# Where TensorE does its batch of row maxima within a step: between scores and probability products, or behind them

## The chip, the cores and the metric

The kernel runs on one core of a Trainium2 chip. The metric is the device time of one execution in microseconds (us); the median of several executions counts. Five engines work side by side, each through its own list of instructions in order: PE (TensorE, the matrix multiplier; PEld is its loading of weights), ACT (ScalarE), DVE (VectorE), POOL (GpSimd) and SP (SyncE, which issues transfers here). They wait for one another through counters called semaphores.

## What is computed

One transformer block on 2048 tokens of width 128: attention with 16 heads of 64 over a low-rank key and value path, a layernorm, a mixture of 8 experts with the best two per token, and a second layernorm. The change lies in the attention:

```python
latent_kv = x @ w_kv_down
kv = latent_kv @ w_kv_up
k, v = (kv[..., :HD], kv[..., HD:])
q = (x @ w_q).reshape(Bx, Tx, N_HEAD, HEAD_SIZE)
att = jnp.einsum('bqhd,bkhd->bhqk', q, k) * scale
att = jnp.where(causal, att, -jnp.inf)
att = jax.nn.softmax(att, axis=-1)
y = jnp.einsum('bhqk,bkhd->bqhd', att, v)
return y.reshape(Bx, Tx, HD) @ w_out
```

## The kernel before, in words

Heads are taken in 8 pairs. Numbers that need more than 16 bits of precision are split into a high and a low half, and a product is made of two or three products of halves. One head's scores are cut into 36 **units** (at most 512 wide, one bank of PSUM, the memory that PE writes its results to), so a pair has 72 units and as many **steps**. In step n PE does, in this order:

- `score(n + 1)`: the scores of the next unit, a product of the high halves (L588), for units on the diagonal a mask (L590), and the products that bring in the low halves and the row's maximum (L591). They go to one of two banks, and ACT makes the exponentials from there (L839), in 32 bits, into a ring of six.
- `pv_hi(n - 1)`: the exponentials' high halves times the values, 4 products of 65 columns (L605) and 4 of 64 (L609), fewer for narrow units.
- `pv_lo(n - 2)`: the low halves, which POOL makes from the exponentials (L1310), times the values, 4 products (L619).

The softmax needs each row's maximum before its scores are made, from 16-bit scores that are taken one head ahead of use. These are 40 tiles (`MAXES`) for each head. Four make a **batch** (`BATCH`), and there is one batch in every third step (`FIRST_MAX, APART = 9, 3`: steps 9, 12, ... 36 of one head, 45, 48, ... 72 of the other). A maximum's product (L542) has 64 rows only, so PE does two at a time, one in each half of the array; the four of a batch go to the four **work banks**. DVE reduces each to a column of maxima: L1006 for tiles off the diagonal, L1003, which adds the mask, for the four tiles of 128, 256, 512 and 384 columns on it. Six batches of a head are of the first kind and four of the second (batches at steps 9, 15, 24, 36, and 45, 51, 60, 72).

The work banks serve other items too, in turn (`bank = k % WORK_BANKS` over all items in a fixed order): the queries and keys of the next pair (`qk`, L490 to L492, eight at steps 13, 16, 19, ... 34, each one step behind a batch), the transposed heads (`turn`, L553, four, of which those at steps 49, 55 and 67 stand one step behind a batch), values (`v`, at steps 6, 7, 42 and 43), and the transposes of the maxima (`row`, L548, at steps 20, 40, 56 and 76). As a batch takes all four banks, the item behind it waits in PE's list (`pe.wait_ge(work_free[item.bank], ...)`, L504) until DVE is done with the batch's first maximum, whose bank it takes. A `qk` or `turn` is read by ACT (L829) and then by DVE (L954), which frees its bank for one maximum of the next batch.

PE's and DVE's lists of the first seven pairs' loop (`BODY_STEPS`) are written out; an iteration begins at step 6 and ends with step 5 of the next pair. The last pair (`LAST_STEPS`) has no `qk`, and no batches after step 36. 24 maxima come in the set-up; the other 616 make 154 batches.

Of the kernel before, what the change touches and what calls it, by code (L numbers as in the profile page):

```python
# [154 lines left out]
def groups(row):  # L155

    out = []
    for item in row:
        if item.work[0] == "max" and item.work[4] % BATCH:
            out[-1].append(item)  # L160
        else:
            out.append([item])
    return out
# [5 lines left out]
def is_first(w):  # L169

    return w[-1] == "first"
# [78 lines left out]
def block_kernel(nc, x, w_kv_down, w_kv_up, w_q, w_out, W1, b1, W2, b2, Wg, bg, out):  # L250
    with ExitStack() as ctx:
# [142 lines left out]
        def base(eng, p, per):  # L394

            return p * per if isinstance(p, int) else eng.snap(p * per)
# [90 lines left out]
        def _(pe):  # L487
# [79 lines left out]
            def score(n, p, u):  # L567

                h, c, parts, _ = unit(n)
                dst = score_bank[n % 2]  # L570
                wait(pe, exps, u + (n - 1))
                if n % NU == 0:

                    nxt = n // UB
                    if p + n == 0:
                        pe.wait_ge(for_score_early, FOR_SCORE)
                    else:
                        pe.wait_ge(for_score[h], (p + nxt + 1) * FOR_SCORE)
                    pe.wait_ge(row_in[h], (2 * (p + nxt) + 1) * DMA)
                elif n % NU == MID:  # L580
                    if p + n // NU == 0:
                        pe.wait_ge(for_score[0], FOR_SCORE)
                    pe.wait_ge(row_in[h], (2 * (p + n // UB) + 2) * DMA)
                for kb, j, at in parts:
                    keys = slice(kb * P, (kb + 1) * P)
                    qs = slice(c * CH + j * P, (c + 1) * CH)
                    part = dst[:, at:at + (TPC - j) * P]
                    nc.tensor.matmul(part, ops[h][:, KA, keys], ops[h][:, QA, qs], start=True, stop=False)  # L588
                    if kb >= c * TPC:
                        nc.tensor.matmul(part[:, 0:P], mask_qk[:, CH - P:CH], ident16[:, :], start=False, stop=False)  # L590
                    last = nc.tensor.matmul(part, ops[h][0:KB, KBS, keys], ops[h][0:KB, QB, qs], start=False, stop=True)  # L591
                last.then_inc(scores, 1)

            def pv_hi(n, u, a):

                h, c, parts, _ = unit(n)
                pe.wait_ge(exps, u + (n + 1))
                if opens(n):
                    nth = (h * NCH + c) + (n // UB) * 2 * NCH
                    if nth >= 2:  # L600
                        pe.wait_ge(normed, a + (nth - 1))
                fresh = opens(n)
                tiles = [(kb, j, slice(at + (j - j0) * P, at + (j - j0 + 1) * P)) for kb, j0, at in parts for j in range(j0, TPC)]
                for kb, j, cols in tiles:
                    nc.tensor.matmul(acc_of(c)[:, j, :], hi_of(prob[:, n % RING, cols]), v_ext[h][:, kb, 0:VW],  # L605
                                     start=fresh, stop=False, skip_group_check=True)
                    fresh = False
                for kb, j, cols in tiles:
                    nc.tensor.matmul(acc_of(c)[:, j, 0:HD], hi_of(prob[:, n % RING, cols]), v_ext[h][:, kb, VW:VX],  # L609
                                     start=False, stop=False, skip_group_check=True)  # L610

            def pv_lo(n, l):

                h, c, parts, _ = unit(n)
                on_pool, count = lo_count(n)
                pe.wait_ge((lo_dve, lo_pool)[on_pool], l[on_pool] + count)
                for kb, j0, at in parts:
                    for j in range(j0, TPC):
                        last = nc.tensor.matmul(acc_of(c)[:, j, :], prob_lo[:, n % RING, at + (j - j0) * P:at + (j - j0 + 1) * P],  # L619
                                                v_ext[h][:, kb, 0:VW], start=False, stop=opens(n + 1), skip_group_check=True)  # L620
                last.then_inc(pv_done, 1)

            def steps_of(p, rows, first, end):
                u, a = base(pe, p, UB), base(pe, p, ACCS)
                l = [base(pe, p, LO_ON_POOL.count(on)) for on in (False, True)]
                whole = [base(pe, p, n) for n in BODY_BANK]
                def pair_of(w, n):

                    if is_first(w):
                        return 0  # L630
                    return p + 1 if w[0] == "qk" or (w[0] in ("max", "row") and (w[1] == 0 or n >= UB)) else p

                for i, row in enumerate(rows):
                    n = first + i
                    if n + 1 < end:
                        score(n + 1, p, u)
                    row = groups(row)
                    for item in (item for group in row[:1] for item in group):
                        do_work(whole, item, pair_of(item.work, n))
                    if 0 <= n - PV_LAG < end:  # L640
                        pv_hi(n - PV_LAG, u, a)
                    for item in (item for group in row[1:2] for item in group):
                        do_work(whole, item, pair_of(item.work, n))
                    if 0 <= n - LAG < end:
                        pv_lo(n - LAG, l)
                    for item in (item for group in row[2:] for item in group):
                        do_work(whole, item, pair_of(item.work, n))

            for row in SETUP_STEPS:
                for item in row:  # L650
                    do_work([0] * WORK_BANKS, item, None)
            far = UB + LEAD + 1
            steps_of(0, [[]] + LEAD_STEPS, -1, far)
            for p in range(PAIRS - 1):
                steps_of(p, BODY_STEPS, LEAD, far)
            steps_of(PAIRS - 1, LAST_STEPS, LEAD, UB)


# [699 lines left out]
```

## Time and profile before

| | |
|---|---|
| Time, median of 3 runs | 800.2 us (799.04 to 801.58) |
| The profiled execution's own time | 800.74 us |
| Its span, first to last instruction | 799.0 us |
| PE busy | 770.7 us (96%) |
| POOL busy | 620.8 us (78%) |
| DVE busy | 599.1 us (75%) |
| ACT busy | 469.0 us (59%) |
| Mean granted TensorE clock | 0.985 of 2.4 GHz |

Busy is the time in which an engine has an instruction in hand. Matmuls overlap, so a row's duration (0.38 us for 512 columns) is longer than the distance from its start to the next one's (0.22 us); distances between starts are the ones to add up. The profiled execution's time is 1.7 us over its span, and 0.5 us over the median. From about 49 to 599 us the seven written-out iterations run.

### The profile page before, as it was taken

The numbers are of one execution on the slowest core, as the hardware profiler recorded it, in microseconds if no ns is written. First come the engines' busy times: TensorE is split into PE (matmuls) and PEld (weight loads), VectorE is DVE, ScalarE is ACT, GpSimd is POOL, SyncE is SP. The second block draws the span as 40 slices with busy tenths as digits, with TensorE's granted clock in tenths as the row PEclk, the third lists the DMA queues.
The fourth block names the chain that finished last, engine by engine and source line by source line (L and its number), as shares of the span: only waits on it lengthen the run. The fifth ranks groups of instructions, "written<-read, shape, count | busy, mean of one in ns | idle before, by whom it ended". The sixth has DMA issues, their size and how long they took to land.

```text
span 799.0 us, 27816 instructions
## 1 busy us (share of the span) xinstructions
PE 770.7 (96%) x11373; PEld 506.8 (63%) x11373; DVE 599.1 (75%) x1556; ACT 469.0 (59%) x811; POOL 620.8 (78%) x632
## 2 busy tenths in 40 slices
PE   6899999999999999999999999999999999889996
PEld 2255766566656665666566656665666678767674
DVE  4878787878787878687868786878687733787787
ACT  4346666665666666656666666666656683335552
POOL 6778899889989998999899889988999993123443
PEclk9699999999999999999999999999999999989999
DMA  4620404040404040404041304120423300000000
GB/s 145 134 63 2 95 2 104 2 94 2 104 2 94 4 102 3 94 14 92 2 95 28 78 2 94 42 65 8 88 52 74 104 3 2 2 2 2 15 14 28
DMA packets 18797, 39.02 MB, mean 49 GB/s; under 512 B 2720, under 2 KB 10304, under 8 KB 18560
## 3 DMA queue, kind: packets, MB, share of 16 engines
q1 hardware_dynamic: 16624, 35.68, 20.1%
q8 instruction: 90, 1.47, 0.8%
q10 hardware_dynamic: 2064, 1.70, 0.7%
q14 instruction: 19, 0.16, 0.1%
HBM read 5.53 MB, written 1.05 MB: 8 GB/s over the span
## 4 chain that ended last, share of the span: by engine, by line
PE 74%; issue 11%; POOL 8%; DVE 2%; ACT 0%; POOLq 0%; DVEq 0%; ACTq 0%
PE bank L588 14%; PE bank L591 14%; PE bank L542 10%; PE bank L605 10%; PE bank L619 8%; PE bank L609 8%; POOL prob_lo L1330 4%; POOL prob_lo L1310 4%; PE bank L490 2%; PE bank L492 2%; PE bank L491 2%; PE bank L590 2%; PE bank L553 2%; DVE part_max L1006 1%; PE bank L548 0%
## 5 line engine op out<-in xcount | busy, mean ns | idle before, releaser
L1310 POOL TENSOR_TENSOR prob_lo<-prob 128x512 f16<-128x512 f32 (+1 forms) x576 | 556.8, 996 | 69.2 <-ACT prob L839 66.1
L839 ACT ACTIVATE prob<-bank 128x512 f32<-128x512 f32 (+1 forms) x576 | 329.0, 574 | 225.8 <-PE bank L591 214.6
L1006 DVE TENSOR_REDUCE part_max<-bank 128x1 f32<-128x512 f32 x384 | 238.1, 682 | 49.9 <-PE bank L542 48.2
L588 PE MATMUL bank<-ops 128*128 128x512 f16 (+3 forms) x640 | 222.3, 347 | 0.3 <-ACT prob L839 0.3
L591 PE MATMUL bank<-ops 128*128 128x512 f16 (+3 forms) x640 | 219.2, 348 | 0.0
L605 PEld LDWEIGHTS bank<-v_ext,prob 128*128 128x128 bf16 x2176 | 128.0, 98 | 113.3 <-issue 33.7
L605 PE MATMUL bank<-v_ext,prob 128*128 128x65 f16 x2176 | 162.0, 194 | 0.7 <-ACT prob L839 0.7
L619 PE MATMUL bank<-v_ext,prob_lo 128*128 128x65 f16 x2176 | 160.2, 194 | 1.0 <-POOL prob_lo L1310 1.0
L609 PE MATMUL bank<-v_ext,prob 128*128 128x64 f16 x2176 | 160.2, 193 | 0.0
L1003 DVE CUSTOM_DVE_ANT_0 bank<-bank,wide_max 128x128 f32<-128x128 f32 (+3 forms) x256 | 117.9, 522 | 13.7 <-PE bank L542 12.2
L619 PEld LDWEIGHTS bank<-v_ext,prob_lo 128*128 128x128 f16 x2176 | 104.9, 98 | 1.5 <-POOL prob_lo L1310 1.4
L1330 POOL TENSOR_TENSOR prob_lo<-prob 128x512 f16<-128x512 f32 x32 | 36.9, 1154 | 88.1 <-ACT prob L906 88.1
L609 PEld LDWEIGHTS bank<-v_ext,prob 128*128 128x128 bf16 x2176 | 105.1, 98 | 0.0
L542 PE MATMUL bank<-ops 64*128 64x512 f16 (+1 forms) x320 | 91.7, 357 | 2.0 <-DVE part_max L1006 1.1
L591 PEld LDWEIGHTS bank<-ops 128*128 128x128 f16 x640 | 62.3, 97 | 12.9 <-issue 0.4
L588 PEld LDWEIGHTS bank<-ops 128*128 128x128 f16 x640 | 62.7, 98 | 1.6 <-ACT prob L839 0.8
L906 ACT ACTIVATE prob<-bank,b1T 128x512 f32<-128x512 f32 x64 | 42.6, 687 | 35.4 <-PE bank L492 35.4
L542 PEld LDWEIGHTS bank<-ops 64*128 64x128 f16 x320 | 19.5, 94 | 63.0 <-issue 52.9
L590 PE MATMUL bank<-ident,wide_max 128*128 128x128 f16 x256 | 56.3, 220 | 0.0
L954 DVE SCALAR_TENSOR_TENSOR pair_qk<-bank,pair_qk 128x512 f16<-128x512 f32 x64 | 43.8, 686 | 10.4 <-ACT pair_qk L829 10.2
L490 PE MATMUL bank<-w2T,prob 128*128 128x128 f16 x256 | 45.6, 222 | 3.3 <-DVE ops L1200 2.0
L492 PE MATMUL bank<-w2T,prob_lo 128*128 128x128 f16 x256 | 45.6, 222 | 0.0
(165 smaller groups left out, 1173.7 us busy)
## 6 DMA issues: line engine op xcount, KB each, us to landing
ops<-pair_qk SPq DMA_DIRECT2D x62, 256.0 KB, 4.4
ops<-pair_qk SPq DMA_DIRECT2D x15, 512.0 KB, 4.6
w2T<-pair_qk SPq DMA_DIRECT2D x8, 256.0 KB, 5.7
w1T<-pair_qk SPq DMA_DIRECT2D x7, 256.0 KB, 6.0
w_cur<-w_all ACTq DMA_DIRECT2D x7, 192.0 KB, 4.9
x_sb<-in_L_attn_x_dram SPq DMA_DIRECT2D x4, 256.0 KB, 4.5
oT<-in_L_attn_w_kv_up_dram SPq DMA_DIRECT2D x1, 1024.0 KB, 8.2
ops<-pair_qk SPq DMA_DIRECT2D x8, 128.0 KB, 2.9
```

The source lines that it names most:

```text
L542: last = nc.tensor.matmul(dst[:, 0:n], ops[h][r, QA, t * P:(t + 1) * P], keys[r, g * CH:g * CH + n], start=True, stop=True)
L588: nc.tensor.matmul(part, ops[h][:, KA, keys], ops[h][:, QA, qs], start=True, stop=False)
L590: nc.tensor.matmul(part[:, 0:P], mask_qk[:, CH - P:CH], ident16[:, :], start=False, stop=False)
L591: last = nc.tensor.matmul(part, ops[h][0:KB, KBS, keys], ops[h][0:KB, QB, qs], start=False, stop=True)
L605: nc.tensor.matmul(acc_of(c)[:, j, :], hi_of(prob[:, n % RING, cols]), v_ext[h][:, kb, 0:VW], start=fresh, stop=False, skip_group_check=True)
L609: nc.tensor.matmul(acc_of(c)[:, j, 0:HD], hi_of(prob[:, n % RING, cols]), v_ext[h][:, kb, VW:VX], start=False, stop=False, skip_group_chec ...
L619: last = nc.tensor.matmul(acc_of(c)[:, j, :], prob_lo[:, n % RING, at + (j - j0) * P:at + (j - j0 + 1) * P], v_ext[h][:, kb, 0:VW], start= ...
L839: nc.scalar.activation(prob[:, n % RING, 0:width], score_bank[n % 2][:, 0:width], ACT.Exp).then_inc(exps, 1)
L1003: ins = nc.vector.tensor_tensor_reduce(src[:, 0:n], src[:, 0:n], mask_qk[:, CH - n:CH], 1.0, NEG, ALU.add, ALU.max, accum_out=part_max[:, ...
L1006: ins = nc.vector.tensor_reduce(part_max[:, t, g:g + 1], src[:, 0:n], AX.X, ALU.max)
L1310: nc.gpsimd.tensor_tensor(prob_lo[:, n % RING, 0:width], src, hi_of(src), ALU.subtract).then_inc(lo_pool, 1)
L1330: nc.gpsimd.tensor_tensor(prob_lo[:, i % HID_RING, :], src, hi_of(src), ALU.subtract).then_inc(hid_lo_pool, 1)
```

## The change

The items of a step come as groups; a batch of maxima is one group. PE does the first group before `pv_hi`, the second before `pv_lo` and the rest at the end. The change takes groups of maxima out of that row and puts them at the end; where a step has no other group, the first two places are filled with empty ones.

```diff
                     if n + 1 < end:
                         score(n + 1, p, u)
                     row = groups(row)
+                    row = [g for g in row if g[0].work[0] != "max"], [g for g in row if g[0].work[0] == "max"]
+                    row = (row[0] + [[], []])[:2] + row[0][2:] + row[1]
                     for item in (item for group in row[:1] for item in group):
                         do_work(whole, item, pair_of(item.work, n))
                     if 0 <= n - PV_LAG < end:
```

No instruction is added or taken away, no other engine's list changes, and items keep their banks.

On PE, the first place is steps 12 and 13 of an iteration. L542 is the batch, L588 and L591 behind it are `score(14)`, and L490 is the start of the `qk` item; names in brackets are semaphores waited for, `work_free2` being that of the bank which the batch's first maximum and the `qk` item share. Before:

```order
L542 MATMUL bank<-ops 128x512 [waits work_free2]
L542 MATMUL bank<-w2T,ops 128x512 [waits work_free3]
L542 MATMUL bank<-ops 128x512 [waits work_free0]
L542 MATMUL bank<-w2T,ops 128x512 [waits work_free1]
L605 MATMUL bank<-v_ext,prob 128x65 [waits exps]
L605 MATMUL bank<-v_ext,prob 128x65 x3
L609 MATMUL bank<-v_ext,prob 128x64 x4
L619 MATMUL bank<-v_ext,prob_lo 128x65 [waits lo_pool]
L619 MATMUL bank<-v_ext,prob_lo 128x65 x3
L588 MATMUL bank<-ops 128x512 [waits exps]
L591 MATMUL bank<-ops 128x512
L490 MATMUL bank<-xT,w_cur 128x512 [waits w_loaded,work_free2]
```

Now, on the same engine at the same place:

```order
L605 MATMUL bank<-v_ext,prob 128x65 [waits exps]
L605 MATMUL bank<-v_ext,prob 128x65 x3
L609 MATMUL bank<-v_ext,prob 128x64 x4
L619 MATMUL bank<-v_ext,prob_lo 128x65 [waits lo_pool]
L619 MATMUL bank<-v_ext,prob_lo 128x65 x3
L542 MATMUL bank<-ops 128x512 [waits work_free2]
L542 MATMUL bank<-w2T,ops 128x512 [waits work_free3]
L542 MATMUL bank<-ops 128x512 [waits work_free0]
L542 MATMUL bank<-w2T,ops 128x512 [waits work_free1]
L588 MATMUL bank<-ops 128x512 [waits exps]
L591 MATMUL bank<-ops 128x512
L490 MATMUL bank<-xT,w_cur 128x512 [waits w_loaded,work_free2]
```

The twelve products with the values went from between the batch and the `qk` item to ahead of the batch; only one unit's scores are left between the batch and the item that takes its first bank.

The second place on PE is steps 56 and 57: L548 is the `row` item of step 56, and L542 the batch of step 57, whose third maximum waits for `work_free3`, the bank of the `turn` item two steps back. Before:

```order
L548 MATMUL bank<-ident,wide_max 128x128 [waits max_step,work_free0]
L605 MATMUL bank<-v_ext,prob 128x65 [waits exps]
L605 MATMUL bank<-v_ext,prob 128x65
L609 MATMUL bank<-v_ext,prob 128x64 x2
L619 MATMUL bank<-v_ext,prob_lo 128x65 [waits lo_pool]
L619 MATMUL bank<-v_ext,prob_lo 128x65 x3
L588 MATMUL bank<-ops 128x512 [waits exps]
L591 MATMUL bank<-ops 128x512
L542 MATMUL bank<-ops 128x512 [waits work_free1]
L542 MATMUL bank<-w1T,ops 128x512 [waits work_free2]
L542 MATMUL bank<-ops 128x512 [waits work_free3]
L542 MATMUL bank<-w1T,ops 128x512 [waits work_free0]
```

Now, with the rows of step 56 up to its last but one left out:

```order
L619 MATMUL bank<-v_ext,prob_lo 128x65 x3
L588 MATMUL bank<-ops 128x512 [waits exps]
L591 MATMUL bank<-ops 128x512
L605 MATMUL bank<-v_ext,prob 128x65 [waits exps]
L605 MATMUL bank<-v_ext,prob 128x65 x3
L609 MATMUL bank<-v_ext,prob 128x64 x4
L619 MATMUL bank<-v_ext,prob_lo 128x65 [waits lo_pool]
L619 MATMUL bank<-v_ext,prob_lo 128x65
L542 MATMUL bank<-ops 128x512 [waits work_free1]
L542 MATMUL bank<-w1T,ops 128x512 [waits work_free2]
L542 MATMUL bank<-ops 128x512 [waits work_free3]
L542 MATMUL bank<-w1T,ops 128x512 [waits work_free0]
```

Here the step's ten products with the values went from behind the batch to ahead of it, between the item that takes a bank and the batch that needs it back.

## Rows read from the trace of the kernel before

**Rows 1.** The page: busy time, share of the span and instructions of each engine.
```profile
PE 770.7 (96%) x11373; PEld 506.8 (63%) x11373; DVE 599.1 (75%) x1556; ACT 469.0 (59%) x811; POOL 620.8 (78%) x632
```

**Rows 2.** One iteration's stretch: length; PE, PEld, DVE, ACT, POOL busy; PE clock; DMA.
```profile
205.90:284.50 78.60, 78.60 (x1234) 50.59 (x1233) 61.16 (x152) 50.38 (x89) 69.66 (x73) 1.00 0.25 52
```

**Rows 3.** Chain of work that ended last, 250 to 280 us, share by line.
```profile
by line: PE bank L591 19.8%; PE bank L588 19.8%; PE bank L542 17.3%; PE bank L605 14.0%; PE bank L619 11.4%; PE bank L609 10.8%; PE bank L553 4.4%; PE bank L590 2.2%; PE bank L548 0.4%
```

**Rows 4.** Timeline, PE, steps 11 to 13: start, us, engine, line, out<-in, form, count.
```profile
290.84 0.29 PE L605 MATMUL bank<-v_ext,prob 128*128 128x65 f16 x4
...
291.21 0.38 PE L588 MATMUL bank<-ops 128*128 128x512 f16 x1
291.43 0.38 PE L591 MATMUL bank<-ops 128*128 128x512 f16 x1
291.74 0.39 PE L542 MATMUL bank<-ops 64*128 64x512 f16 x1
...
292.27 0.30 PE L605 MATMUL bank<-v_ext,prob 128*128 128x65 f16 x4
...
292.65 0.38 PE L588 MATMUL bank<-ops 128*128 128x512 f16 x1
...
293.08 0.38 PE L490 MATMUL bank<-xT,w_cur 128*128 128x512 f16 x1
```

**Rows 5.** Timeline, DVE, first reduction of step 12's batch; in brackets, idle time before.
```profile
292.16 0.69 DVE L1006 TENSOR_REDUCE part_max<-bank 128x1 f32<-128x512 f32 x1 [0.57 <-PE bank L542]
```

**Rows 6.** Timeline, PE and PEld, a late `qk` item (step 13, seventh iteration).
```profile
529.24 0.10 PEld L490 LDWEIGHTS bank<-xT,w_cur 128*128 128x128 f16 x1 [0.45 <-DVE part_max L1006]
...
529.26 0.38 PE L490 MATMUL bank<-xT,w_cur 128*128 128x512 f16 x1
```

**Rows 7.** Timeline, DVE and PE: step 18's first reduction, step 19's `qk`.
```profile
299.36 0.69 DVE L1006 TENSOR_REDUCE part_max<-bank 128x1 f32<-128x512 f32 x1 [0.49 <-PE bank L542]
...
300.40 0.38 PE L490 MATMUL bank<-xT,w_cur 128*128 128x512 f16 x1
```

**Rows 8.** Timeline, DVE and PE: end of step 15's first reduction, step 16's `qk`.
```profile
295.90 0.14 DVE L1003 DVE_READ_ACCUMULATOR2_ANT part_max<- 128x1 f32 x1
...
296.70 0.38 PE L490 MATMUL bank<-xT,w_cur 128*128 128x512 f16 x1
```

**Rows 9.** Timeline, PE and DVE, steps 48 to 51: the `turn` item's way to its bank.
```profile
335.88 0.41 DVE L1042 TENSOR_TENSOR heads_out<-bank,recip 128x256 f32<-128x256 f32 x1
...
336.21 0.68 DVE L954 SCALAR_TENSOR_TENSOR oT<-bank,oT 128x512 f16<-128x512 f32 x1
...
336.59 0.38 PE L542 MATMUL bank<-ops 64*128 64x512 f16 x1
336.95 0.33 PE L542 MATMUL bank<-w1T,ops 64*128 64x384 f16 x1
```

**Rows 10.** Timeline, PE and DVE: batches of steps 15 and 21 waiting within themselves.
```profile
295.48 0.38 PE L542 MATMUL bank<-ops 64*128 64x512 f16 x1
295.63 0.33 PE L542 MATMUL bank<-w2T,ops 64*128 64x384 f16 x1
...
302.16 0.28 DVE L1016 TENSOR_SCALAR max_rows<-bank 8x128 f16<-8x128 f32 x1 [0.31 <-PE bank L548]
...
302.73 0.39 PE L542 MATMUL bank<-ops 64*128 64x512 f16 x1
...
303.09 0.39 PE L542 MATMUL bank<-ops 64*128 64x512 f16 x1
```

**Rows 11.** Timeline, PE, the set-up: a change of rows in use behind a short product.
```profile
23.52 0.19 PE L492 MATMUL bank<-w_cur,latT 128*128 128x64 f16 x1
23.64 0.23 PE L542 MATMUL bank<-ops 64*128 64x128 f16 x1
```

**Rows 12.** Timeline, ACT and POOL: the exponentials that step 12 uses.
```profile
290.31 0.60 ACT L839 ACTIVATE prob<-bank 128x512 f32<-128x512 f32 x1 [0.56 <-PE bank L591]
...
290.02 1.04 POOL L1310 TENSOR_TENSOR prob_lo<-prob 128x512 f16<-128x512 f32 x1
```

## The prediction

> **What bounds the kernel now.** I read the page's engine lines first. PE is busy 96% of the span, no other engine over 78% [rows 1]. A busy PE need not be a full one, so I looked next at one iteration of the written-out loop by stretches: 78.6 us long, PE busy throughout at a granted clock of 1.00 (2.4 GHz), POOL for 69.7 us, DVE for 61.2 us [rows 2]. Then the chain of work that ended last: from 250 to 280 us each piece of it is a PE product [rows 3]. So what PE gains or loses in the seven iterations moves the end one for one, and every wait that PE takes in is paid. Last came the timelines of the steps with a batch, on PE, DVE and the weight loads, since the change can only move who waits for whom there.
>
> **What the change does.** It adds and removes no instruction. In each step with a batch the products with the values (up to 12) go ahead of the four maxima. These steps issue no transfer, and no queue is passed. I cost it in four parts.
>
> **1. The item behind the batch comes sooner than its bank.** Take steps 12 and 13 [rows 4]. The batch starts at 291.74 and the `qk` item, which needs the bank of the batch's first maximum, at 293.08, that is 1.34 us later. DVE begins that maximum at 292.16 and ends it at 292.85 [rows 5], 1.11 us behind the batch's start; it had been idle for 0.57 us before, so it started as soon as the product was there, and will do so 1.11 us behind the batch wherever that stands. A bank is taken 0.06 us after the DVE instruction that frees it ends: 336.89 to 336.95 for a `turn`'s bank [rows 9]. So the item could have started 1.17 us behind the batch; 0.17 us are in hand. The change takes the products with the values out of this stretch, 292.27 to 292.65, 0.38 us [rows 4]. The item then arrives 0.96 us behind the batch and waits 0.21 us. Queued behind it on PE are the step's products with the values and the next scores, for which ACT and then POOL wait, so nothing covers it.
>
> Nine items of an iteration stand so behind a batch off the diagonal. At steps 13, 28, 31, 49 and 67 the stretch is like this one. At 19, 22, 34 and 55 more stands in it (masked scores, or a batch that waits within itself). For step 19: bank ready at 299.36 + 0.69 + 0.06 = 300.11, item at 300.40 less 0.38 = 300.02 [rows 7]; it waits 0.09 us. For the items behind a batch on the diagonal (16 and 25) DVE's first reduction is of 128 columns only and ends at 296.04, and the item, at 296.70 less 0.38 = 296.32, still finds its bank free [rows 8]. Per iteration 5 x 0.21 + 4 x 0.09 = 1.41 us, in seven iterations **9.9 us lost**. The last pair has no such item.
>
> That the wait costs no more than its length is taken from a late `qk` of this trace: its weight load starts at 529.24, its product at 529.26 [rows 6]. By the Trainium skill, page "TensorE: Matmul & The Clock Gate", section "LDWEIGHTS (loading the stationary operand)", a load takes its columns divided by 1.2 in ns, which I estimate at 107 ns for 128; paid in full at each of the 63 waits it would add 6.7 us. The rows show 0.02 us, and they decide.
>
> **2. Waits that shrink.** Today four batches of an iteration wait within themselves for the bank of a `qk` or `turn`. At step 51 the fourth maximum starts 0.36 us behind the third [rows 9], where 0.05 would do (the two streams that end there differ by 128 columns at 2.4 GHz): 0.31 lost. At step 15 it is 0.15 less 0.05 = 0.10; at step 21 the second half starts 0.36 behind the first in place of 0.22, 0.14 lost [rows 10]; step 57 is like 21. At 51 and 15 DVE works without a break from one batch to the release (no idle time is shown ahead of either of the last two instructions at 51 [rows 9]), so the release moves with the batch before, by 0.38 us. The batch that waits moves by 0.38 too, and by the new wait of the item in between, 0.21. So 0.21 of the 0.31 at step 51 is not a new loss but one taken earlier, and the 0.10 at step 15 goes too. At 21 and 57 DVE waits 0.31 us for the `row` item before it frees the bank [rows 10]; that item moves by the 0.09 of its `qk` or `turn` and no more, so the bank is free before the batch, now 0.47 us later, asks. Per iteration 0.21 + 0.10 + 2 x 0.14 = 0.59, **4.1 us won back**.
>
> **3. Going in and out of the batch.** From a score product of 512 columns to the batch takes 0.31 us in place of 0.22 [rows 4]: 0.09 us are lost as PE goes from 128 rows to 64. Behind a short product of 64 columns (0.03 us at 2.4 GHz) the same change took 0.12 us, again 0.09 lost [rows 11]. There is one change in and one out either way, so this costs nothing. A block of products with the values takes 0.37 us behind scores and 0.38 behind a batch [rows 4]. The change sets them behind scores everywhere: 0.01 us in some 150 batches, **1.5 us won** (0 to 3, as the rows are rounded to 0.01).
>
> **4. The products with the values, now earlier.** They come forward by the batch and its way in and out, 292.27 less 291.65, about 0.62 us. In step 12 the exponentials of unit 11 are there at 290.91 and the low halves of unit 10 at 291.06 [rows 12]; the products would start at 291.65 and 291.89. Cover is left, 0.7 us or more, and the part costs nothing. If POOL were that late, PE would wait for it in each batch. What POOL gets to do is set by the scores, which stay where they are in a step.
>
> **Sum.** 9.9 - 4.1 - 1.5 = +4.3 us on the profiled execution's 800.74 us (span 799.0 and 1.7 around it): 805.0. That execution lies 0.5 us over the median of the three runs, 800.2, so the forecast for the median is **804.5 us**. About 0.3% (2.4 us) is what a measurement of this kernel can tell from no change.
>
> **The rivals.**
> *The waits only replace others.* If DVE timed the other seven items' steps as it does step 51, each new wait would be one taken earlier. Then parts 1 and 2 cancel and only part 3 is left: 800.2 - 1.5 = 798.7, or with half of them cancelled 802. For it: DVE is busy for 61 of 78.6 us. Against: it is idle for 0.49 to 0.57 us ahead of the batches shown [rows 5, 7].
> *Each wait costs more than its length,* because the item's weights can't be brought in while the scores run. With 0.03 us or the whole 0.10 of the load's own row [rows 6] at 63 waits, 806.4 to 810.8. Against it stand the 0.02 us from load to product there, which is a single case.
> *Faster.* The mechanism is at the nine items: should DVE have the first maximum done within 0.90 us of the batch's start in place of 1.11, because the 0.42 us from product to reduction shrink when PE goes on to scores and not to short products, no item waits. What is left are the gains at steps 21 and 57, 7 x 0.28 = 2.0, and part 3's 1.5: 796.7. It would take half of that 0.42 away; nothing in the rows does.
> *The clock falls.* PE would stop briefly at nine places an iteration that had none. In the trace it stops at four (0.10 to 0.31 us) and the granted clock of the stretch stays 1.00 [rows 2]. A fall to 1.2 GHz for 10 us in each iteration would cost 7 x 5 = 35 us: 840. By the Trainium skill, page "TensorE: Matmul & The Clock Gate", section "A second HAM failure mode: psum-queue depth-cycling", a product loop that cycles through PSUM banks and idles briefly between its groups can swing between the two levels; in this trace such stops have not done it.
>
> **How the numbers follow.** Forecast 0.62 (its own range 802 to 807: 0.03 us more or less at each of 63 waits is 1.9 us, and part 3's bounds), waits replaced 0.17, waits dearer 0.10, faster 0.08, clock 0.03. The range of 800 to 808.5 us leaves out the faster case, the clock, the lower half of the replaced waits and the upper of the dearer ones, some 0.2 in all. Slower by over 0.3% (over 802.6): 0.57 of the forecast, the dearer waits and the clock, 0.70. Within 0.3%: the rest of the forecast and the replaced waits, 0.22. Faster: 0.08.
>
> **What would show it.** PE's first `qk` product (L490) and first `turn` product (L553) start 1.17 us behind their batch at the five places and show idle time put down to the reductions (L1006); at 16 and 25 they show none. The batches of 15, 21 and 57 no longer wait, that of 51 waits 0.10 us. An iteration is 79.2 us long in place of 78.6, the last pair's length is unchanged. No product of L605 or L619 waits longer than before. I am wrong if DVE's reductions start sooner or later behind the batch than 0.42 us, if idle time turns up at L605 or L619, or if the waits of 51 stay as long.

## The result, and the profile after

The changed kernel takes **807.15 us** (median of 6 runs, 806.63 to 808.97) beside 799.88 us of the kernel before on the same chip: a ratio of 1.0082, 95% interval 1.0067 to 1.0097, so 5.4 to 7.8 us slower. Forecast were 804.5 us, 4.3 us slower. The direction and the place were right, the size was too small by 2 to 3 us (the medians differ by 7.3 us, the ratio stands for 6.6).

The page of the profiled execution, engine line, answers to [rows 1]:

```profile
PE 774.1 (96%) x11373; PEld 518.7 (64%) x11373; DVE 595.8 (74%) x1556; ACT 470.6 (58%) x811; POOL 621.4 (77%) x632
```

Every engine has the instructions it had, and none is nearer to its limit. The span grew from 799.0 to 804.9 us. To see where, take the same product in two neighbouring iterations. In the timeline of PE, the `qk` product of step 13, first in the kernel before, then in the changed one:

```profile
136.02 0.38 PE L490 MATMUL bank<-xT,w_cur 128*128 128x512 f16 x1
...
214.55 0.38 PE L490 MATMUL bank<-xT,w_cur 128*128 128x512 f16 x1
```

```profile
138.07 0.39 PE L490 MATMUL bank<-xT,w_cur 128*128 128x512 f16 x1
...
217.53 0.39 PE L490 MATMUL bank<-xT,w_cur 128*128 128x512 f16 x1
```

An iteration went from 78.53 to 79.46 us, +0.93; seven make 6.5 us, or 6.7 with the two single waits of 0.4 to 0.5 us that the iterations of either kernel hold. The iterations begin 0.9 us later. Most of that stands in the set-up, ahead of every batch that the change moves: its first `qk` product starts at 11.61 in place of 10.94 us (in the experiments between 10.84 and 12.04). Behind the iterations, 1.7 us are missing. The last pair takes as long as before, and behind it the change moves nothing; the windows (length; PE, PEld, DVE, ACT, POOL busy; PE clock; DMA) show a granted clock of 0.97 there in the kernel before and 1.00 now. First before, then after:

```profile
593.00:799.00 206.00, 190.62 (x2682) 142.89 (x2679) 140.87 (x427) 102.57 (x173) 107.58 (x106) 0.97 0.11 29
```

```profile
135.21:214.68 79.47, 79.30 (x1235) 52.20 (x1232) 60.85 (x153) 50.54 (x89) 69.59 (x73) 1.00 0.24 50
...
601.00:804.00 203.00, 188.12 (x2673) 142.21 (x2668) 139.50 (x427) 102.45 (x173) 107.95 (x105) 1.00 0.11 29
```

So the profiled executions differ by 0.9 + 6.7 - 1.7 = 5.9 us, and the iterations are the part that the change explains. Inside an iteration the clock stayed at 1.00 (2.4 GHz), as it was in [rows 2]; PE's new stops did not lower it.

Now the first place of the change, steps 12 and 13 of the iteration that [rows 4, 5] show. Timeline of PE, its weight loads and DVE in the changed kernel; in brackets, idle time before and what ended it (line numbers of DVE and ACT are 2 higher than before):

```profile
296.23 0.39 PE L542 MATMUL bank<-ops 64*128 64x512 f16 x1
...
296.66 0.69 DVE L1008 TENSOR_REDUCE part_max<-bank 128x1 f32<-128x512 f32 x1 [0.93 <-PE bank L542]
...
296.77 0.10 PEld L588 LDWEIGHTS bank<-ops 128*128 128x128 f16 x1 [0.42 <-ACT prob L841]
296.77 0.39 PE L588 MATMUL bank<-ops 128*128 128x512 f16 x1
...
297.00 0.38 PE L591 MATMUL bank<-ops 128*128 128x512 f16 x1
297.40 0.10 PEld L490 LDWEIGHTS bank<-xT,w_cur 128*128 128x128 f16 x1 [0.52 <-DVE part_max L1008]
297.41 0.39 PE L490 MATMUL bank<-xT,w_cur 128*128 128x512 f16 x1
```

Read it from the DVE row. The reduction starts 0.43 us behind its batch, ends at 297.35, and 0.06 us later the `qk` item starts: 1.18 us behind the batch, where 1.17 were worked out. PE was through with the scores at 297.22 (297.00 and the 0.22 that a stream of 512 columns takes), so it stood 0.19 us. The page's rows hide this stop: a row of 0.38 us overlaps the next start, so PE's idle time shows nothing. It stands with the weight load, as 0.52 us put down to DVE's reduction.

Steps 15 and 16, 18 and 19, 21 and 22 in the timeline of PE (answering to [rows 7, 8, 10]):

```profile
300.12 0.23 PE L542 MATMUL bank<-ops 64*128 64x128 f16 x1
...
300.72 0.38 PE L591 MATMUL bank<-ops 128*128 128x512 f16 x1
300.94 0.38 PE L490 MATMUL bank<-xT,w_cur 128*128 128x512 f16 x1
...
303.53 0.39 PE L542 MATMUL bank<-ops 64*128 64x512 f16 x1
...
304.57 0.22 PE L591 MATMUL bank<-ops 128*128 128x128 f16 x1
304.70 0.39 PE L490 MATMUL bank<-xT,w_cur 128*128 128x512 f16 x1
...
307.35 0.39 PE L542 MATMUL bank<-ops 64*128 64x512 f16 x1
...
307.57 0.38 PE L542 MATMUL bank<-ops 64*128 64x512 f16 x1
...
308.52 0.39 PE L490 MATMUL bank<-xT,w_cur 128*128 128x512 f16 x1
```

At step 16 the item follows the scores at 0.22 us: no wait, as forecast for the batches on the diagonal. At 19 it starts 1.17 us behind the batch; the scores of 128 columns before it took 0.05, so it waits 0.08. At 21 the second half of the batch follows the first at 0.22 where it took 0.36: that wait is gone. But just for this the item of step 22 comes earlier, and waits 0.19 us and not 0.09.

Step 51 on DVE and PE (answering to [rows 9]):

```profile
341.54 0.68 DVE L956 SCALAR_TENSOR_TENSOR oT<-bank,oT 128x512 f16<-128x512 f32 x1
...
342.16 0.38 PE L542 MATMUL bank<-ops 64*128 64x512 f16 x1
342.27 0.33 PE L542 MATMUL bank<-w1T,ops 64*128 64x384 f16 x1
```

The fourth maximum follows the third at 0.11 us in place of 0.36. The waits, read this way in each iteration, agree from iteration to iteration within 0.01 us.

### The profile page after: what moved, and what is told of

The parts are those of the page before. It is cut to its first block, busy times and chain, and to the rows that moved or that the text cites. A ratio compares the mean times of both kernels' runs of the same rounds, so it can differ in the third digit from the quotient of the medians.

```text
span 804.9 us, 27816 instructions
## 1 busy us (share of the span) xinstructions
PE 774.1 (96%) x11373; PEld 518.7 (64%) x11373; DVE 595.8 (74%) x1556; ACT 470.6 (58%) x811; POOL 621.4 (77%) x632
## 4 chain that ended last, share of the span: by engine, by line
PE 74%; issue 11%; POOL 8%; DVE 2%; ACT 0%; POOLq 0%; DVEq 0%; ACTq 0%
PE bank L588 16%; PE bank L591 14%; PE bank L542 9%; PE bank L605 8%; PE bank L609 8%; PE bank L619 8%; POOL prob_lo L1332 4%; POOL prob_lo L1312 4%; PE bank L490 3%; PE bank L492 2%; PE bank L491 2%; PE bank L553 2%; PE bank L590 2%; DVE part_max L1008 1%; PE bank L548 0%
## 5 line engine op out<-in xcount | busy, mean ns | idle before, releaser
L588 PE MATMUL bank<-ops 128*128 128x512 f16 (+3 forms) x640 | 224.0, 350 | 0.4 <-ACT prob L841 0.4
L591 PE MATMUL bank<-ops 128*128 128x512 f16 (+3 forms) x640 | 219.3, 348 | 0.0
L605 PEld LDWEIGHTS bank<-v_ext,prob 128*128 128x128 bf16 x2176 | 139.9, 98 | 91.2 <-ACT prob L841 1.4
L605 PE MATMUL bank<-v_ext,prob 128*128 128x65 f16 x2176 | 160.4, 194 | 0.8 <-ACT prob L841 0.7
L619 PE MATMUL bank<-v_ext,prob_lo 128*128 128x65 f16 x2176 | 160.1, 194 | 1.0 <-POOL prob_lo L1312 1.0
L619 PEld LDWEIGHTS bank<-v_ext,prob_lo 128*128 128x128 f16 x2176 | 105.0, 98 | 1.5 <-POOL prob_lo L1312 1.4
L609 PEld LDWEIGHTS bank<-v_ext,prob 128*128 128x128 bf16 x2176 | 105.2, 98 | 0.1
L588 PEld LDWEIGHTS bank<-ops 128*128 128x128 f16 x640 | 62.2, 97 | 54.1 <-ACT prob L841 48.8
L542 PE MATMUL bank<-ops 64*128 64x512 f16 (+1 forms) x320 | 89.5, 356 | 2.0 <-DVE part_max L1008 1.1
L591 PEld LDWEIGHTS bank<-ops 128*128 128x128 f16 x640 | 62.5, 98 | 12.9 <-issue 0.4
L831 ACT ACTIVATE pair_qk<-bank 128x512 f16<-128x512 f32 x64 | 38.3, 598 | 16.8 <-PE bank L492 13.2
L490 PE MATMUL bank<-w2T,prob 128*128 128x128 f16 x256 | 44.5, 219 | 3.1 <-DVE ops L1202 2.4
L1202 DVE SCALAR_TENSOR_TENSOR ops<-bank,w_all,ops 128x128 f32<-128x128 f32 x128 | 36.1, 344 | 12.1 <-PE bank L492 11.9
```

What stands on the lines that cost most here:

```text
L542: last = nc.tensor.matmul(dst[:, 0:n], ops[h][r, QA, t * P:(t + 1) * P], keys[r, g * CH:g * CH + n], start=True, stop=True)
```

## Experiments

Two theories were held against each other. **Banks late**: the loss is PE waiting at the nine items whose bank DVE has not yet freed, less the waits inside batches that shrink. **Order itself**: the new order costs something at each of an iteration's 20 batches, by its changes between products of 64 and 128 rows or its weight loads, wherever the items stand. Ratios are those to the kernel before on the same chip, with 95% intervals. Line numbers behind an edit move by the rows that it adds.

### Which batches are moved

In each of these the new row of the diff stands under a condition on the step. First, all batches but the nine ahead of a late item go last:

```diff
                     row = groups(row)
+                    if n not in (12, 18, 21, 27, 30, 33, 48, 54, 66):
+                        row = [g for g in row if g[0].work[0] != "max"], [g for g in row if g[0].work[0] == "max"]
+                        row = (row[0] + [[], []])[:2] + row[0][2:] + row[1]
```

> The batches of the nine steps that a qk or turn item follows (12, 18, 21, 27, 30, 33, 48, 54, 66) stand in their old place, all others stay last. Theory BANK (the item behind a batch waits for DVE's first reduction): no wait at L490 or L553 any more, and the batches of 15, 51 and 57 are relieved of the 0.09, 0.29 and 0.15 us that they waited within themselves, while 21 keeps its 0.14; 7 x 0.53 = 3.7 us faster than the kernel before, ratio 0.995. Theory ORDER (the cost lies in a batch standing last as such: the way in and out of it, or the products with the values ahead of it, whatever DVE does): 11 of an iteration's 20 batches still stand last, so 11/20 of the 6.5 us: ratio 1.0045.

Measured: 799.49 us, ratio **0.9971** (0.9957 to 0.9986). In the timeline of PE, the `qk` product of step 13 in two iterations, and the last two maxima of the batch of step 51 in a later one:

```profile
136.52 0.38 PE L490 MATMUL bank<-xT,w_cur 128*128 128x512 f16 x1
...
214.56 0.38 PE L490 MATMUL bank<-xT,w_cur 128*128 128x512 f16 x1
...
336.93 0.38 PE L542 MATMUL bank<-ops 64*128 64x512 f16 x1
336.99 0.32 PE L542 MATMUL bank<-w1T,ops 64*128 64x384 f16 x1
```

An iteration takes 78.04 us, 0.49 less than before: no item waits, and step 51 keeps nothing of its 0.31. Forecast were 0.53; the batch of step 66, which stayed, now waits 0.07 us within itself. Eleven moved batches make the kernel faster; the loss belongs to the other nine. Next, those nine alone:

```diff
+                    if n in (12, 18, 21, 27, 30, 33, 48, 54, 66):
```

> Only the batches of steps 12, 18, 21, 27, 30, 33, 48, 54 and 66 go last; those of 15, 51 and 57 and all others stay between scores and high products. Banks late (what the changed kernel's trace suggests): the waits at the nine items come back, 1.38 us an iteration, and the second products behind them 0.2; step 21 is relieved of 0.15; DVE's release at 15, 51 and 57 moves with the batch before while the batch that needs the bank does not, so their waits grow by 0.14 to 0.18 each, 0.47 in all. Together 1.9 us in each of 7 iterations, 13 us, ratio 1.0165 (1.012 to 1.019): worse than the whole change. Order itself (each batch moved costs its share, wherever it stands): 9 of 20 batches, 0.45 of 6.5 us, ratio 1.0037.

Measured: 816.73 us, ratio **1.0182** (1.0160 to 1.0204). Timeline of PE, step 13 of two iterations and step 51:

```profile
139.01 0.39 PE L490 MATMUL bank<-xT,w_cur 128*128 128x512 f16 x1
...
219.56 0.39 PE L490 MATMUL bank<-xT,w_cur 128*128 128x512 f16 x1
...
344.76 0.38 PE L542 MATMUL bank<-ops 64*128 64x512 f16 x1
345.24 0.33 PE L542 MATMUL bank<-w1T,ops 64*128 64x384 f16 x1
```

80.55 us, 2.02 more than before, with fewer moves than the whole change: order itself would have it cheaper. The nine items wait 1.38 us, as in the changed kernel, and DVE, released later, now holds up the batches that did not move: 0.48 us at step 51 in place of 0.36, and 0.16, 0.14, 0.04 and 0.08 more at 15, 36, 57 and 69. Steps 36 and 69 were not in the list of places.

Then those that should matter to nobody, and the three whose waits shrink. The list of the first has ten steps, but 39 and 42 hold no batch, so eight batches move, and not the ten of the forecast:

```diff
+                    if n in (9, 24, 36, 39, 42, 45, 60, 63, 69, 72):
```

> Only the ten batches go last whose item, if one stands behind them, is not late and which wait for no item (steps 9, 24, 36, 39, 42, 45, 60, 63, 69, 72). Banks late: nothing waits more or less, the way in and out costs the same; 0.03 us an iteration either way, ratio 1.000 (0.9985 to 1.0015). Order itself: 10 of 20 batches moved cost half of 6.5 us, ratio 1.004.

Measured: 802.70 us, ratio 1.0022 (1.0005 to 1.0038). With eight batches order itself would cost 8/20 of 6.5 us, ratio 1.003, so the time lies between the two forecasts and decides little. The iteration decides: order itself would add 8/20 of 0.93, nearly 0.4 us, to it, and the profile shows 0.06 us more in an undisturbed one, with a new wait of 0.07 at step 66 in it. Seven make 0.4 us; that the other 1.3 us of the median are in no iteration that the trace shows, I leave open.

```diff
+                    if n in (15, 51, 57):
```

> Only the batches of steps 15, 51 and 57 go last. Banks late: their waits of 0.14, 0.35 and 0.15 us shrink to the 0.05 of two streams of different length or to none, 0.53 us in each of 7 iterations, and no item behind them waits: 3.7 us faster, ratio 0.9954 (0.994 to 0.997), at least as good as the version with eleven batches last (0.9971). Order itself: 3 of 20 batches moved cost 1 us, ratio 1.0012.

Measured: 799.13 us, ratio **0.9962** (0.9948 to 0.9976). The waits at 15, 51 and 57 are gone, but an iteration fell to 78.15 us only, 0.38 less and not 0.53. The timeline of DVE and PE at step 60 shows why:

```profile
424.71 0.68 DVE L1009 TENSOR_REDUCE part_max<-bank 128x1 f32<-128x512 f32 x1
...
425.22 0.38 PE L542 MATMUL bank<-ops 64*128 64x512 f16 x1
...
425.45 0.33 PE L542 MATMUL bank<-w1T,ops 64*128 64x384 f16 x1
```

The fourth maximum now starts 0.23 us behind the third, and 0.06 us behind the end of the reduction of batch 57 that frees its bank (424.71 + 0.68 = 425.39): DVE is later since batch 57 is, and batch 60 stands where it stood. So that one was moved too:

```diff
+                    if n in (15, 51, 57, 60):
```

> The batches of steps 15, 51, 57 and 60 go last. In the version with three of them (0.9962) the profile shows the fourth maximum of step 60 waiting: it starts 0.223 us behind the third in place of 0.057, since DVE's release there moved with batch 57 and batch 60 did not. Banks late: with batch 60 moved too that wait of 0.166 us goes, an iteration falls from 78.15 to 77.99 us, 1.1 us in seven, ratio 0.9948 (0.993 to 0.996). Order itself: 4 of 20 batches moved, a fourth one more, so slower than with three: 0.9966 or more.

Measured: **797.69 us, ratio 0.9946** (0.9926 to 0.9965), the lowest of all versions, though its interval overlaps that of the version with three. Timeline of PE, step 13 of two iterations and step 60:

```profile
137.50 0.38 PE L490 MATMUL bank<-xT,w_cur 128*128 128x512 f16 x1
...
215.47 0.38 PE L490 MATMUL bank<-xT,w_cur 128*128 128x512 f16 x1
...
424.72 0.38 PE L542 MATMUL bank<-ops 64*128 64x512 f16 x1
424.78 0.32 PE L542 MATMUL bank<-w1T,ops 64*128 64x384 f16 x1
```

77.97 us an iteration, where 77.99 were expected; the fourth maximum follows at 0.06.

### Where the batch or the item stands

The batch between high and low products, a third place; the edit against the kernel before:

```diff
                     row = groups(row)
+                    if any(g[0].work[0] == "max" for g in row):
+                        row = [[]] + row
```

> The batch between high and low products with the values. Theory BANK: only the high products (0.25 us) leave the stretch from batch to item; the item comes 1.09 us behind the batch, its bank is free at 1.16: waits of 0.07 us at six of the nine places and none at 19, 34 and 55, some 0.15 us an iteration of second products behind a wait, and 0.48 us won back at 15, 21, 51 and 57: 7 x 0.1 = 0.6 us slower, ratio 1.001. If a wait did not depend on the distance, its 0.19 us would stay and the ratio be 1.008. Theory ORDER: between the two kernels, about 1.004.

Measured: 802.70 us, ratio 1.0010 (0.9996 to 1.0023). Timeline of PE, steps 12 and 13:

```profile
136.98 0.39 PE L542 MATMUL bank<-ops 64*128 64x512 f16 x1
...
137.87 0.38 PE L591 MATMUL bank<-ops 128*128 128x512 f16 x1
138.16 0.39 PE L490 MATMUL bank<-xT,w_cur 128*128 128x512 f16 x1
```

The item again starts 1.18 us behind the batch, but now only 0.07 us after the scores have passed. Six items wait so (that of step 22 0.13, as its batch no longer waits within itself), and none waits at 19, 34 and 55. Moving the batch two thirds of the way brings a third of the wait: the wait is what is missing to a fixed time, not a price of the order.

All items last, behind the value products, and the batches with them:

```diff
                     row = groups(row)
+                    row = [[], []] + row
```

> All batches last, and every other work item (qk, turn, v, row) last in its step too. Theory BANK: between a batch and the item behind it there is again a block of products with the values (0.37 us), so the item comes 1.34 us behind the batch and its bank is free at 1.16: no wait, and the distances from item to next batch are those of the kernel before, so the waits within 15, 21, 51 and 57 come back as well. Ratio 1.000, at most 0.003 off. Theory ORDER: batches are last as in the change, ratio 1.008 or more.

Measured: 804.66 us, ratio 1.0043 (1.0027 to 1.0059). Timeline of PE at steps 13 and 15:

```profile
137.01 0.29 PE L619 MATMUL bank<-v_ext,prob_lo 128*128 128x65 f16 x4
137.14 0.38 PE L490 MATMUL bank<-xT,w_cur 128*128 128x512 f16 x1
...
139.54 0.38 PE L542 MATMUL bank<-ops 64*128 64x512 f16 x1
139.69 0.33 PE L542 MATMUL bank<-w2T,ops 64*128 64x384 f16 x1
```

With the value products back between batch and item, the item runs on without a stop, and the wait of 0.15 us at step 15 is back, as forecast. Yet the time is above the forecast. An iteration is 0.17 us longer than before, which I find in products that follow a short stream or the change of rows: second score products +0.15, transposes +0.12, scores behind a `row` item +0.13 and mask products +0.07, less 0.3 in the value products. That makes 1.2 us of 3.4. The profiled execution also holds four single waits of 0.3 to 0.7 us (one on a transfer of weights at step 13 of the seventh iteration), where the kernel before has two of 0.4; whether the others come with the order is open. So a price of the order exists, but it is small beside the 1.38 us of the items.

### DVE's first reduction shortened

The item's bank is free sooner if DVE reads only half of the columns of the first maximum; the kernel leaves the other half out of its maxima. Order and PE's work stay. First in the changed kernel:

```diff
-SHIFT = 8.0
+SHIFT = -60.0
...
+                        n = n // 2 if i % BATCH == 0 and not is_first(w) else n
```

> The changed kernel, with DVE reducing only 256 of the 512 columns of the first maximum of each batch off the diagonal (the set-up's apart), and the constant shift of the exponents at -60; half of those tiles' columns are left out of the maxima. Theory BANK: the first bank is free 0.27 us sooner, 0.89 us behind the batch, before the item comes at 0.96: no wait at L490 or L553, 7 x (1.34 + 0.22) = 11 us faster than the change and about 4.5 us faster than the kernel before, ratio 0.9945. Theory ORDER: DVE's being 0.27 us sooner helps only the batches that wait within themselves, at most 2.5 us of the 6.5: ratio 1.005 or more.

Measured: 798.47 us, ratio **0.9959** (0.9943 to 0.9975), some 10 us less than the changed kernel. Timeline of PE and its loads, step 13:

```profile
291.59 0.39 PE L542 MATMUL bank<-ops 64*128 64x512 f16 x1
...
292.36 0.38 PE L591 MATMUL bank<-ops 128*128 128x512 f16 x1
292.49 0.10 PEld L490 LDWEIGHTS bank<-xT,w_cur 128*128 128x128 f16 x1 [0.26 <-DVE part_max L1009]
292.57 0.38 PE L490 MATMUL bank<-xT,w_cur 128*128 128x512 f16 x1
```

The weight load starts 0.90 us behind the batch and the product follows the scores at 0.21: no wait in the order that was to be dear. The same edit in the kernel before is the counterpart:

> The kernel before with the first maximum of each batch off the diagonal reduced over 256 of its 512 columns (the other half of those tiles is left out of the maxima, which are lowered by a larger shift). It is the counterpart of the same edit in the changed kernel, which brought that from 1.0082 to 0.9959. Banks late: here no item waits, so only the waits within batches can shrink: 0.09 at step 15 and up to 0.29 at 51, 0.14 at 21 and 57 untouched (they hang on the row item); 0.1 to 0.4 us an iteration, ratio 0.997 (0.9955 to 0.9995), so the edit is worth 2 us here and 9.9 us there. DVE as such (a lighter DVE speeds the kernel whatever the order): the same 10 us as there, ratio 0.988.

Measured: 798.66 us, ratio 0.9961 (0.9945 to 0.9977). An iteration falls by 0.37 us, 0.09 at step 15 and 0.27 at 51. A lighter DVE is worth 3 us there and 10 us in the new order; the difference is the nine items. With it, the two orders stand at 0.9959 and 0.9961. Their iterations take 77.86 us in the new order and 78.15 in the old, and 0.27 of these 0.29 us are the waits at 21 and 57 that the old order keeps: apart from the banks the new order costs next to nothing.

## Why the prediction was right in direction and short in size

**1. The item behind the batch comes sooner than its bank.** Forecast: nine items, five with 0.21 and four with 0.09 us, 1.41 an iteration. Measured: six with 0.19 (13, 22, 28, 31, 49, 67) and three with 0.08 (19, 34, 55), 1.38. The sum held, with two errors in it that nearly cancel. Step 22 was counted as if its batch still waited within itself, although part 2 took that wait away; and the other waits are 0.02 shorter, since the scores behind the batch start their second product 0.01 later and the block taken out was 0.37 and not 0.38 us. None at 16 and 25, as forecast. The rest of the argument, that DVE's release hangs on the batch alone, is borne out by the shortened reduction and by the third place of the batch.

**2. Waits that shrink.** Forecast 0.59 us won an iteration, measured 0.60: 0.09 at 15, 0.27 at 21 and 57 together, 0.24 at 51, which keeps a wait of 0.06 where 0.10 were forecast.

**3. Going in and out of the batch.** This is a term that failed. Forecast 0.21 us won an iteration (1.5 us in all, bounds 0 to 3), measured 0.05. The value products did become shorter, by 0.24, and the way in and out by 0.01, summed over the starts of one iteration. But behind a batch now stand scores, and their second product starts 0.23 us behind the first in place of 0.22 [rows 4]: 0.14 us an iteration, and 0.06 more at the mask products. I had priced the change of rows by the product that follows it, and not by the one after that.

**4. The products with the values, now earlier.** Right: the idle time ahead of L605 and L619 is 0.8 and 1.0 us in the whole run, 0.7 and 1.0 before. By the distances between starts, too, no wait above 0.03 us stands there in the iterations but a single one of 0.26, behind a `row` item.

**Not in the sum: what follows behind a late product.** This is the other step that failed: the prediction put it at nothing. That a wait costs no more than its length was taken from the load and the product of one `qk` item [rows 6], and holds: 0.01 us between them at 297.40. But the product after it is late too. In a `turn` item, step 49, weight loads and products of the four transposes, first before and then after:

```profile
334.23 0.54 PEld L553 LDWEIGHTS bank<-ident,heads_out 128*128 128x128 f32 x4 [0.15 <-DVE part_max L1006]
334.40 0.60 PE L553 MATMUL bank<-ident,heads_out 128*128 128x128 f32 x4
```

```profile
339.55 0.42 PEld L553 LDWEIGHTS bank<-ident,heads_out 128*128 128x128 f32 x4 [0.52 <-DVE part_max L1008]
339.55 0.66 PE L553 MATMUL bank<-ident,heads_out 128*128 128x128 f32 x4
```

Before, the first load starts 0.17 us ahead of its product, while the scores still run; after, load and product both start when the bank is free. The second load takes 0.14 us and can begin only behind the first, so the second transpose comes 0.17 us behind the first in place of 0.11. The four take 0.66 us in place of 0.60, at three items an iteration; with 0.06 at the second products of the `qk` items this is 0.22 us an iteration, 1.5 us in all. The Trainium skill, page "TensorE: Matmul & The Clock Gate", section "Step-by-step: what each phase is for", says that PE pulls a weight load ahead of a running product while products stay in their order. The rows before agree (0.17 us ahead); the rows after show what is lost when the load has to wait with its product. Of the same page of the Trainium skill, section "LDWEIGHTS (loading the stationary operand)", the estimate of 107 ns to be paid at each wait was weighed in the prediction and set aside; measured were 0.01 us at a `qk` item's first product, and 0.06 for the whole of a `turn` with its loads of 0.14.

**Sum.** 1.38 - 0.60 - 0.05 + 0.22 = 0.95 us an iteration, where 0.93 were measured; forecast were 0.61. The gap of 0.34 us, 2.4 us in seven iterations, is 0.16 of part 3 and 0.22 of the second products, less 0.04 in parts 1 and 2. Both are one omission: the second product behind a stop or a change of rows was not priced. What the medians differ by beyond the 6.5 us of the iterations lies within the interval. The 807.15 us stand just over the 802 to 807 that the prediction gave its own sum, in the part of the whole range that it left to dearer waits.

**The rivals.** *The waits only replace others* fell: at 51, the place it was built on, 0.24 of the 1.38 us replaced one. *Each wait costs more than its length* was half right: not at the waiting product, but at the next one, by 0.06 at a `turn` and 0.01 at a `qk`. Over the 63 waits that is 0.02 each, near the 0.03 of the rival's lower figure and far from its 0.10. *Faster* by a sooner reduction: it starts 0.43 us behind the batch, 0.42 before [rows 4, 5]. In the experiment that frees the bank within 0.90 us no item waits, as the rival says; that the ratio too is near, 0.9959 where its 796.7 of 800.2 us is 0.9956, is partly luck, since the waits at 15 and 51 also went there and part 3 gave almost nothing. *The clock* stayed at 1.00 through the iterations. The Trainium skill, page "TensorE: Matmul & The Clock Gate", section "A second HAM failure mode: psum-queue depth-cycling", tells of a kernel whose products cycled through PSUM banks with brief idle times between groups, and whose clock swung between the two levels. Here nine more stops of 0.08 to 0.19 us an iteration, through four banks in turn, did not bring that about.

## What to carry to other kernels

Where items share buffers in turn, write down for each the time from the buffer's last use to its release, and the work in list order that covers it: whatever is moved out of that stretch is paid for at the item, whatever is moved into it shortens a wait, and both can be summed from one trace before anything is run; here these two came out at 0.82 us an iteration where 0.78 were measured. Move only the pieces that wait; four of twenty batches gave 0.5%, all twenty cost 0.8%. After each such move look at the next user of the released buffer, since a later release holds up the piece that stayed (step 60), and price a stop by the two products behind it, not by one.

## What the runs showed of the hardware that was not expected

A weight load of 128 columns takes 0.10 us for 16-bit operands and 0.14 for 32-bit ones (means of 98 ns at L588 and 140 at L553); the first after a stop is nearly free (0.01 us to its product), the second shows. And idle time of the weight loader can grow with no loss at all. In the groups by line, weight loads of the first score product, before and then after (busy, mean ns, idle before it and what ended it):

```profile
L588 PEld LDWEIGHTS bank<-ops 128*128 128x128 f16 x640 | 62.7, 98 | 1.6 <-ACT prob L839 0.8 <-issue 0.7
```

```profile
L588 PEld LDWEIGHTS bank<-ops 128*128 128x128 f16 x640 | 62.2, 97 | 54.1 <-ACT prob L841 48.8 <-issue 5.2
```

52 us more stand there because the load no longer goes ahead across the change from 64 to 128 rows and starts with its product (296.77, 0.42 us put down to ACT). Before, the load of the first value product behind the batch stood in the same way, put down to the issue:

```profile
292.27 0.18 PEld L605 LDWEIGHTS bank<-v_ext,prob 128*128 128x128 bf16 x4 [0.42 <-issue]
```

From the batch's start to the next product it takes 0.53 us before (291.74 to 292.27 [rows 4]) and 0.54 now (296.23 to 296.77). Read alone, the row of L588 would have blamed ACT for a loss that is none.
